# Folding values into output weights, quartering an attention, and moving norms, biases and constant factors in an eight-layer block

### Which function is being tuned?

```python
x = x + xattn0(norm(x), ctx)      # one head, masked
x = x + experts0(norm(x))         # 8 experts, 128 -> 128 -> 128, the best one
x = x + xattn1(norm(x), ctx)      # 16 heads of 64, projected by Wo
x = x + experts1(norm(x))         # 8 experts, 128 -> 512 -> 128, the two best, then a norm
x = x + xattn2(norm(x), ctx)      # one head
x = x + lowrank(norm(x))          # (x U1 V1 + b1) -> gelu -> U2 V2
x = x + xattn3(ctx, norm(x))      # 8 heads of 64, keys are 77 context rows and 128 tokens
x = x + block3(norm(x))           # 16-head self attention, then 8 experts 128 -> 512 -> 128

# xattn1
q, k, v = (y @ W.T + b for each)  # heads of 64
a = softmax(q k^T / 8)
out = concat_heads(a @ v) @ Wo.T
```

### What does the change do?

Five things, and new order strings for all engines:

1. For the second attention, values with their bias are made transposed (`v1T`), multiplied by the output weights of each head (`vo`), and the probabilities are multiplied by `vo` directly; the projection and its constant go.
2. The 8-head attention is exponentiated, scaled and turned in four quarters of two heads, not two halves of four.
3. The normalised tokens are written by GpSimd right after its power, not by VectorE.
4. In norms 2 and 5 the last feature is a column of ones; its weights are replaced by the bias and subtracted from the others (the features of a normalised token sum to zero). This replaces the mean subtracted from the weights.
5. The factors and context keys of later layers are a stage of their own (`Factors`), in tile 0's banks, after that tile's second expert layer; and the later part of each attention is a stream of its own ("e", "f"), whose steps the strings place singly.

```diff
-        def norm_apply_dve(dve, ch, n, t):
-            dve.wait_ge(rstd_ready[t], n + 1)
-            dve.tensor_scalar(norm_dst(n, t), norm_src(n, t), mv[:, t, 0:1], rstd[:, t:t + 1],
-                              ALU.subtract, ALU.mult).then_inc(xn_ready[t], 1)
...
+            if n in (0, 4):
+                return
+            width = P - 1 if n in (2, 5) else P
+            pool.wait_ge(rstd_ready[t], n + 1)
+            pool.tensor_scalar(norm_dst(n, t)[:, 0:width], norm_src(n, t)[:, 0:width], mv[:, t, 0:1], rstd[:, t:t + 1],
+                               ALU.subtract, ALU.mult).then_inc(xn_ready[t], 1)
...
+            def out_pe(s, pe, g):
+                for j in range(4):
+                    c = g % 2 * 4 + j
+                    at, v = (3 * C1 + c) * P, c * NK + g // 2 * KC
+                    for half in range(2):
+                        p = slice(half * D1, (half + 1) * D1)
+                        ins = pe.matmul(s.b[(2 * g + half) % 3][0:KC, j * P:(j + 1) * P],
+                                        v1T[p, v:v + KC], l1_w[p, at:at + P], start=True, stop=True)
+                ins.then_inc(k1_psum, 1)
...
+                pool.tensor_copy(out[:, :, P - 1], W("l1_bq")).then_inc(wq1_ready, 1)
                 for half in range(2):
                     c = slice(half * C1 // 2, (half + 1) * C1 // 2)
...
+                    pool.tensor_tensor(out[:, c, 0:P - 1], w[:, c, 0:P - 1], w[:, c, P - 1:P].to_broadcast((P, C1 // 2, P - 1)),
+                                       ALU.subtract).then_inc(wq1_ready, 1)
...
-            def weigh_pe(s, pe, half):
-                pe.wait_ge(L1.pt_ready[s.t], L1.u0 + 2 * half + 2)
-                for j in range(8):
-                    h = 8 * half + j
-                    at = (s.t * H1 + h) * D1
-                    ins = pe.matmul(s.b[2 * half][j % 2 * D1:(j % 2 + 1) * D1, j // 2 * P:(j // 2 + 1) * P], v1[:, at:at + D1],
-                                    s.pT[0:KC, h * P:(h + 1) * P], start=True, stop=True)
-                ins.then_inc(L1.o_psum[s.t], 1)
-
-            def project_pe(s, pe, half):
-                pe.wait_ge(L1.o_ready[s.t], L1.h0 + half + 1)
-                for c in range(4 * half, 4 * half + 4):
-                    at = (3 * C1 + c) * P
-                    ins = pe.matmul(s.projected, s.oT[:, c * P:(c + 1) * P], l1_w[:, at:at + P],
-                                    start=(c == 0), stop=(c == C1 - 1))
-                if half == 1:
+            def weigh_pe(s, pe, u):
+                pe.wait_ge(L1.pt_ready[s.t], L1.ta0 + u + 1)
+                for h in range(4 * u, 4 * u + 4):
+                    ins = pe.matmul(s.projected, s.pT[0:KC, h * P:(h + 1) * P], vo[s.t][:, h * P:(h + 1) * P],
+                                    start=(h == 0), stop=(h == H1 - 1))
+                if u == 3:
                     ins.then_inc(L1.w_psum[s.t], 1)
...
+        class Factors(Stage):
+
+
+
+            b = side[0][0:3]
+
+            def pe(s, pe):
+                b0, b1, b2 = s.b
+                pe.wait_ge(u1_ready, 2)
+                pe.wait_ge(y_used[0], 2 * E)
+                pe.matmul(b0[:, :], W("f2_u1"), W("f2_v1"), start=True, stop=True).then_inc(uv_psum, 1)
+                yield
...
             def pool(s, pool, order):
-                for u in range(2):
+                for u in range(4):
                     pool.wait_ge(L3.sums[s.t], L3.u0 + u + 1)
-                    e = s.e[:, u * 1024:u * 1024 + 4 * K3].rearrange("p (h k) -> p h k", h=4)
-                    pool.tensor_tensor(e, e, s.rr[:, 4 * u:4 * u + 4, None].to_broadcast((P, 4, K3)),
+                    e = s.e[:, u * 512:u * 512 + 2 * K3].rearrange("p (h k) -> p h k", h=2)
+                    pool.tensor_tensor(e, e, s.rr[:, 2 * u:2 * u + 2, None].to_broadcast((P, 2, K3)),
                                        ALU.mult).then_inc(L3.p_ready[s.t], 1)
...
+        streams["e"] = [Late(stage) for stage in streams["a"]]
+        streams["f"] = [Late(stage) for stage in streams["b"]]
```

More of the change, by code:

```diff
@@ L159, in each @@
             return [sb(f"{name}{t}", shape) for t in range(T)]
-        qT, v3l = each("qT", [P, C3 * P]), each("v3l", [P, H3 * D3])
+        early = sb("early", [P, 2 * T * C3 * P])
+        qT, v3l = [[early[:, (i * T + t) * 512:(i * T + t + 1) * 512] for t in range(T)] for i in range(2)]
+        v1T = early[:, 0:C1 * NK]
         lsK, lsV = v3l, each("lsV", [P, HS * WS])
         ebuf, pT = each("ebuf", [P, 2 * 1024]), each("pT", [P, 2 * 1024])
-        oT = [l1_w[:, (1 + t) * C1 * P:(2 + t) * C1 * P] for t in range(T)]
+        oT = [l1_w[:, (2 + t) * C1 * P:(3 + t) * C1 * P] for t in range(T)]
         mx, rs, rr = each("mx", [P, 16]), each("rs", [P, 16]), each("rr", [P, 16])
@@ L288, in pool, with late_pe, late_act, late_dve @@
                 yield
+            def late_pe(s, pe):
+                yield from ()
+            def late_act(s, act):
+                yield from ()
+            def late_dve(s, dve, ch):
+                yield from ()
+        class Late(Stage):
+            def __init__(s, stage):
+                s.pe, s.act, s.dve = stage.late_pe, stage.late_act, stage.late_dve
+            def pool(s, pool, order):
+                yield from ()
         l0_psum, a0_ready, bias0_ready = sems("l0_psum", "a0_ready", "bias0_ready")
@@ L688, in build, with rows_pe, fold_pe @@
             b = side[1][0:3]
+            def rows_pe(s, pe, first, r):
+                c0, c1 = K1_ROUNDS[r]
+                for c in range(c0, c1):
+                    at = (first + c) * P
+                    ins = pe.matmul(s.b[r][:, (c - c0) * NK:(c - c0 + 1) * NK], l1_w[:, at:at + P], ctxT[:, :],
+                                    start=True, stop=True)
+                ins.then_inc(k1_psum, 1)
+            def fold_pe(s, pe, r):
+                c0, c1 = K1_ROUNDS[r]
+                for c in range(c0, c1):
+                    for half in range(2):
+                        p = slice(half * D1, (half + 1) * D1)
+                        ins = pe.matmul(s.b[(2 * r + half) % 3][:, (c - c0) * NK:(c - c0 + 1) * NK],
+                                        wq1[p, c * P:(c + 1) * P], k1[p, c * NK:(c + 1) * NK], start=True, stop=True)
+                ins.then_inc(k1_psum, 1)
+            def out_pe(s, pe, g):
+                for j in range(4):
+                    c = g % 2 * 4 + j
+                    at, v = (3 * C1 + c) * P, c * NK + g // 2 * KC
+                    for half in range(2):
+                        p = slice(half * D1, (half + 1) * D1)
+                        ins = pe.matmul(s.b[(2 * g + half) % 3][0:KC, j * P:(j + 1) * P],
+                                        v1T[p, v:v + KC], l1_w[p, at:at + P], start=True, stop=True)
+                ins.then_inc(k1_psum, 1)
             def pe(s, pe):
@@ L694, in pe @@
                 pe.wait_ge(in_l1k, 16)
[L695 to L723, removed]
@@ L724, in pe @@
-                pe.wait_ge(in_l1v, 16)
[L725 to L737, removed]
@@ new lines, in pe @@
+                yield
+                pe.wait_ge(bias0_ready, 1)
+                s.rows_pe(pe, C1, 1)
+                yield
+                s.rows_pe(pe, C1, 2)
+                yield
+                pe.wait_ge(in_l1v, 16)
+                pe.wait_ge(k1d_ready, 1)
+                s.rows_pe(pe, 2 * C1, 0)
+                yield
+                pe.wait_ge(k1a_ready, 1)
+                s.rows_pe(pe, 2 * C1, 1)
+                yield
+                pe.wait_ge(k1d_ready, 2)
+                s.rows_pe(pe, 2 * C1, 2)
@@ new lines, in pe @@
+                yield
+                pe.wait_ge(wq1_ready, 3)
+                pe.wait_ge(k1d_ready, 3)
+                pe.wait_ge(k1a_ready, 2)
+                s.fold_pe(pe, 0)
+                yield
+                pe.wait_ge(k1d_ready, 4)
+                pe.wait_ge(a1a_ready, 1)
+                s.fold_pe(pe, 1)
+                yield
+                pe.wait_ge(a1d_ready, 1)
+                pe.wait_ge(a1a_ready, 2)
+                s.fold_pe(pe, 2)
+                yield
+                pe.wait_ge(in_l1o, 16)
@@ new lines, in pe @@
+                pe.wait_ge(a1d_ready, 2)
+                pe.wait_ge(a1a_ready, 3)
+                s.out_pe(pe, 0)
+                yield
+                pe.wait_ge(a1d_ready, 3)
+                pe.wait_ge(voa_ready, 1)
+                s.out_pe(pe, 1)
+                yield
+                pe.wait_ge(vod_ready, 1)
+                pe.wait_ge(voa_ready, 2)
+                s.out_pe(pe, 2)
+                yield
+                pe.wait_ge(vod_ready, 2)
+                pe.wait_ge(voa_ready, 3)
@@ L746, in pe @@
+                s.out_pe(pe, 3)
                 yield
@@ L752, in a1_at, with vo_at, biased_act @@
                 return dst, src
+            def vo_at(s, g, half):
+                dst = vo[g // 2].rearrange("k (c h d) -> k c h d", c=C1, h=2)[:, g % 2 * 4:g % 2 * 4 + 4, half, :]
```

(248 more changed lines are left out.)

344 lines of the change are left out of this document (111 added, 233 removed).

### Where does the old version spend its time?

The page is one execution under the profiler, slowest core; times in us unless marked ns, Lnnn a source line. Parts: engine busy times, 40 slices in busy tenths (PEclk is TensorE's granted clock), DMA queues, the critical chain, the costliest instruction groups (busy, mean ns, idle before and its releaser), DMA issues.

```text
span 198.8 us, 3600 instructions; the slowest of 8 cores (194.1 to 198.8 us)
## 1 busy us (share of the span) xinstructions
PE 167.7 (84%) x1292; PEld 144.7 (73%) x1292; DVE 106.9 (54%) x342; ACT 110.5 (56%) x334; POOL 41.1 (21%) x77
## 2 busy tenths in 40 slices
PE   2986999689959999999846869799838859999995
PEld 2976758567748999999625757578534639999994
DVE  2257977885587135421655553686686942323112
ACT  3244766785596446676521503964257676486760
POOL 1220020332034021000233020346142732200000
PEclk9999999999995799999965587999966699999999
DMA  6899999996000000000000000000000000000000
GB/s 135 203 373 363 319 317 350 354 350 251 30 0 3 0 3 3 0 0 3 0 0 0 2 3 0 0 2 3 0 0 0 3 0 0 3 2 0 3 0 26
DMA packets 2753, 15.43 MB, mean 78 GB/s; under 512 B 432, under 2 KB 1200, under 8 KB 1840
## 3 DMA queue, kind: packets, MB, share of 16 engines
q1 hardware_dynamic: 2592, 15.01, 23.5%
q10 hardware_dynamic: 144, 0.20, 0.3%
HBM read 15.07 MB, written 0.13 MB: 76 GB/s over the span
## 4 chain that ended last, share of the span: by engine, by line
PE 67%; DVE 11%; DMA 6%; POOL 5%; issue 4%; ACT 4%; SPq 1%; DVEq 0%; POOLq 0%
PE psum L476 16%; PE psum L462 15%; DMA l_w<-in_l 6%; PE psum L849 3%; PE psum L1212 2%; PE psum L1191 2%; POOL ebuf L1518 2%; PE psum L1544 2%; PE psum L1352 2%; PE psum L857 2%; PE psum L735 2%; PE psum L841 2%; PE psum L720 1%; PE psum L835 1%; PE psum L1167 1%
## 5 line engine op out<-in xcount | busy, mean ns | idle before, releaser
L536 ACT ACTIVATE ebuf<-psum,small 128x128 f32<-128x128 f32 x144 | 40.3, 377 | 15.9 <-PE psum L462 15.9
L476 PE MATMUL psum<-f_w,ebuf 128*128 128x128 f32 x288 | 38.5, 280 | 2.1 <-ACT cwT L522 1.2
L462 PE MATMUL psum<-xnT,f_w 128*128 128x128 f32 x288 | 38.9, 283 | 0.0
L476 PEld LDWEIGHTS psum<-f_w,ebuf 128*128 128x128 f32 x288 | 35.3, 194 | 3.7 <-issue 2.4
L462 PEld LDWEIGHTS psum<-xnT,f_w 128*128 128x128 f32 x288 | 35.5, 196 | 0.8 <-issue 0.7
L248 POOL TENSOR_TENSOR rstd<-ve,mhalf 128x1 f32<-128x1 f32 x18 | 9.9, 554 | 61.9 <-DVE ve L236 48.1
L549 DVE SCALAR_TENSOR_TENSOR small<-psum,cw,small 128x128 f32<-128x128 f32 x32 | 11.0, 350 | 17.1 <-PE psum L476 16.3
L549 DVE SCALAR_TENSOR_TENSOR moe<-psum,cw,moe 128x128 f32<-128x128 f32 x16 | 5.4, 349 | 11.5 <-PE psum L476 11.3
L260 PE MATMUL psum<-small,xn 128*128 128x128 f32 x14 | 4.9, 352 | 7.5 <-DVE xn L243 7.3
L260 PEld LDWEIGHTS psum<-small,xn 128*128 128x128 f32 x14 | 2.3, 163 | 10.8 <-DVE xn L243 10.3
L1518 POOL TENSOR_TENSOR ebuf<-ebuf,rr 128x512 f32<-128x512 f32 x8 | 8.3, 1042 | 7.6 <-DVE rr L1473 7.6
(11 more groups left out here) (226 smaller groups left out, 339.0 us busy)
## 6 DMA issues: line engine op xcount, KB each, us to landing
f_w<-in_f SPq DMA_DIRECT2D x4, 2048.0 KB, 32.2
l_w<-in_l SPq DMA_DIRECT2D x4, 512.0 KB, 13.1
small<-in_small SPq DMA_DIRECT2D x1, 1458.5 KB, 17.1
f_w<-in_f SPq DMA_DIRECT2D x1, 1024.0 KB, 11.9
l_w<-in_l SPq DMA_DIRECT2D x1, 1024.0 KB, 18.9
rows<-in_rows SPq DMA_DIRECT2D x1, 320.0 KB, 13.2
small<-in_small SPq DMA_DIRECT2D x1, 216.0 KB, 6.7
small<-in_small ACTq DMA_DIRECT2D x1, 192.0 KB, 3.1
```

The source lines that it names most:

```text
L462: ins = pe.matmul(s.hidden(k), s.w1(k // M.fc, k % M.fc), tok(xnT, s.t), start=True, stop=True)
L476: ins = pe.matmul(s.y_at(e), s.h_at(e, c), s.w2(e, c), start=(c == 0), stop=(c == M.fc - 1))
L536: act.activation(s.h_at(k // M.fc, k % M.fc), s.hidden(k), M.func, bias=W(M.b1)[:, k:k + 1]).then_inc(hT_ready[t], 1)
```

### How long did it take before?

| | |
|---|---|
| median time of 3 runs | 199.44 us (199.03 to 199.66) |
| the profiled execution's time | 200.57 us |
| its span, slowest core | 198.8 us (cores 194.1 to 198.8) |
| TensorE busy | 167.7 us (84%) |
| VectorE busy | 106.9 us (54%) |
| ScalarE busy | 110.5 us (56%) |
| GpSimd busy | 41.1 us (21%) |
| TensorE's share of the chain that ended last | 67% |

### What was predicted before the run?

It took the kernel to be bound by TensorE in the expert layers and by a relay of short steps in the attentions between; -4 + 1.5 - 1.5 + 1 - 1.5 = -4.5 us gave 195.0 us, range 190.5 to 200.0.

### What happened to the run time?

Run time went up by 1.0%.

Over 20 executions each, the changed kernel took 202.55 us (199.06 to 207.28) and the kernel before 199.12 us (196.68 to 202.3). The ratio is 1.0103, 95% interval 1.0066 to 1.014: slower, where 195 us was forecast. Medians here cover every execution; ratios, and the mean granted clocks of all eight cores given with them, only the undisturbed ones, so a ratio and two medians needn't give the same distance.

A forecast was written before the change was run, and what follows sets the result against it.

The forecast's parts named there:

- the norms on GpSimd: At the normalised tiles: GpSimd writing them saves a hop each, but its pass is slower; counted as zero.
- the other terms of the prediction: All terms but the norms, counted zero: -4 + 1.5 - 1.5 + 1 - 1.5 = -4.5 us.
- The moved factors: Third and fourth layers' constant factors, moved behind tile 0's second expert layer: 4 us off the early chain, 1.5 us back.
- Weighing with projection: Second attention: projection (4.2 us) goes, weighing 5.3 to about 8.4 us; 1.1 us less TensorE, about 1.5 us with copies saved.
- The quarters: 8-head attention: GpSimd starts on half of a 1.56 us multiply and next steps overlap; 1.5 us off over two tiles.
- Values times output weights: Second attention: product costs about 5.8 us, replacing values and constant of about the same size; 1 us charged.
- The way to the other side: New orders put wider weighing and moved factors before chain work, norms add 0.2 us at some 14 places: 202 us; slower 0.17.
- the wider weighing: Second attention, in the slower case: weighing without paired 64-wide halves stands ahead of work the chain needs, 3 us.

### Why was the prediction wrong?

- **Main cause: the norms on GpSimd.** The prediction said that norms on GpSimd "save a hop each but GpSimd's pass is slower: I count zero". That step failed. With 14 of the 16 normalised tiles written by VectorE again, the changed kernel took 195.27 instead of 202.54 us; with only these tiles moved to GpSimd, the kernel before took 204.15 instead of 199.25 us. So this part costs 5 to 7 us, more than everything else in the change brings. A GpSimd pass is 0.80 us against about 0.40 us on VectorE. A hop is indeed saved, as GpSimd does both the power and the tile, but it is worth nothing: from GpSimd's power to its next pass 0.09 us go by, to VectorE's 0.03 us. All 14 tiles lie in a relay (variance on VectorE, power on GpSimd, tile, transpose on TensorE, copy), and about ten are in the chain of work that ended last in the changed kernel (3.3% of 200.6 us is eight passes, and two more go into the experts' tile).
- **Why 7 us and not 4.** The 0.4 us of a pass times ten is 4 us, and TensorE's waits for these tiles shrank by 3.6 us when VectorE wrote them. The mean granted clock rose with it, from 0.935 to 0.950, and at like clock (0.946 to 0.948) a core took about 5 us less. When three unread products filled the waits at 10 norms and GpSimd kept its pass, the changed kernel went from 202.54 to 195.16 us and its clock from 0.935 to 0.980; with filled waits, VectorE's pass was worth 3.2 us more by the ratios and 4.5 us by the medians (190.66 us with both). So some 3 to 5 us are the pass, and the other 2 to 4 us go with the clock: work at 1.2 GHz around longer waits. The Trainium skill, TensorE: Matmul & The Clock Gate, section "What's actually happening", says that "the default state is throttled, and activity releases the throttle"; the filled run agrees, with 0.935 to 0.980.
- **It isn't only the length of the pass.** With the tiles moved to GpSimd in the kernel before, TensorE's waits for normalised tiles grew by 0.6 us, but those for the last attention's probabilities, which GpSimd multiplies, grew from 2.7 to 6.6 us on the slowest core. The mean clock hardly fell (0.935 to 0.931). In the changed kernel these waits were 2.6 us with GpSimd's tiles and 3.1 us with VectorE's, so there this didn't matter.
- **The rest of the sum.** With VectorE writing the 14 tiles the change is worth 0.98 (0.9726 to 0.9874) of the kernel before, 4.0 us, where the other terms of the prediction summed to 4.5 us. That is partly luck: none of these terms was tried alone, and the traces show two that came otherwise.
- **The moved factors** were forecast to take 4 us off the chain before the second attention and to give back 1.5 us in a stretch behind tile 0's second expert layer where TensorE was busy 5.99 of 10 us. They ran inside tile 1's experts instead, where TensorE was busy all the time, and 3.4 us of them stand in the chain there. Between 100 and 110 us TensorE is busy 6.54 us where it was 5.99. The thin stretch was not filled.
- **An early start didn't reach the end.** The kernel before lets tile 1 go first from norm 4 on; the changed one keeps tile 0 first. Its first tile reached the norm of the 8-head attention 14.7 us earlier than the first tile before, but the next norm only 1.5 us earlier, and the second tile, with which the kernel ends, was 1.1 and 2.7 us late. How much this hides was not tried alone.
- **Terms that held.** Weighing with projection fell by 1.3 us of TensorE (1.1 forecast). The quarters made GpSimd's multiply in the 8-head attention 0.87 us instead of 1.56 us. Values times output weights cost 4.4 us, not the 5.8 forecast. What each is worth in the time stays unmeasured.
- **The way to the other side** was named with the right engine, "slower norms on GpSimd add about 0.2 us at each", but at less than half its price: one norm measured 0.53 us from variance to transpose. Its 202 us was close by luck: it also charged 3 us for the wider weighing, which was not slower (8.2 us of TensorE for 9.5).
- **Still open:** whether the kernel before would gain from filled waits too. The 10 norms were picked for the changed kernel, where TensorE was idle just before nine of them; in the kernel before it was idle before four, so there the products added 7.7 us of TensorE's work on cores of like clock, and the kernel took 201.83 instead of 198.99 us.

### What carries over to other kernels?

Before a step in a relay changes its engine, look for a row of the same form there, not merely of the same size, and multiply the difference by the number of times that the relay passes it; here a pass that is 0.4 us longer, at about ten norms, cost 5 to 7 us. Look also at what else the new engine does behind the step, for that comes later too. Moving work off a half-idle engine (VectorE was busy 54%) brought nothing here, as the new engine sits in the chain. When TensorE waits in many short gaps, try filling them, but pick the places from this kernel's own trace: the same three products at the same 10 norms took 7 us off one kernel and added 2 to 3 us to its sister, whose tiles go in the other order.

### What did the runs show of the hardware?

- What a pass costs on GpSimd depends on its form, not on its size alone. A tile scaled and shifted by two columns took 0.80 us for 128x128; an addition of two tiles of that size took 0.46 us in the same trace (timeline of GpSimd, changed kernel):

```profile
116.32 0.46 POOL L1588 TENSOR_TENSOR small<-small,rows 128x128 f32<-128x128 f32 x1
```

Integers scaled and shifted by two constants, 128x154 of them, took GpSimd 0.33 us in the kernel before. That kernel had no pass with two columns on GpSimd, so no row of it gave the price. The Trainium skill, GPSIMD Engine Reference, section "Engine selection", has GpSimd at about half of VectorE's speed where two tiles are read and roughly at line rate where one is. This trace differs: the form that reads one tile took 0.80 us, twice the 0.38 to 0.42 us (means of ten) of the same form on VectorE, and longer than the form that reads two. The measurement decides.

- Three unread products of 128x128 ahead of 10 norms, 0.83 us for the three at full clock, took 7.4 us off the changed kernel and raised its mean granted clock from 0.935 to 0.980; with the norms on VectorE too, one core ran the whole kernel at a granted clock of 1.0, in 184.5 us.
